# Building the later query and key stacks with TensorE's selection, and reordering the last stage of a transformer layer

## The chip, the cores and the metric

The kernel runs on one Trainium2 chip, on 8 cores that exchange nothing while they run. The metric is the device time in microseconds of the slowest core. Two cores share one of the four batch elements: each owns every second tile of 512 rows, 1,024 rows in all, and computes the keys and values of all 2,048.

## The reference

```python
def attn(x, W_attn, b_attn, W_proj, b_proj):           # x (4, 2048, 256), 16 heads of 16
    q, k, v = split(x @ W_attn + b_attn, 3)
    scores = einsum('bhqd,bhkd->bhqk', q, k) / 4, causal
    return (softmax(scores) @ v) @ W_proj + b_proj
def bitlinear(x, w):                                   # w to -1, 0, 1 by rows, times a scale
    return x @ (ternary(w) * scale).T
def ffn(x, ...):
    h = bitlinear(x, w_fc) + gate * (x @ v.T @ fast_b.T @ u.T)   # hidden 1024
    return bitlinear(relu(h) ** 2, w_proj)
x = x + attn(layernorm(x)); out = x + ffn(layernorm(x))
```

All is float32. The kernel keeps near float32 precision by splitting a number into a high part (rounded to the matmul's fp32r format) and a low part (the rest), and adding three products: high × high, high × low, low × high.

## The kernel before

The program has three stages, and each engine runs its part of one after the other. Nothing schedules at run time: an engine's instructions stand in a fixed order and wait on semaphores.

**First stage (`build_qkv`).** For four chunks of 512 rows: layer norm on VectorE, transposes on TensorE, projections to q, k and v. ScalarE writes the high parts of q and k (L951) into `parts`, a tile that lies over the later `probs` buffer, and VectorE the low parts (L889).

**Stacks.** Attention wants q and k of a head in another layout, called a stack: a group of 64 partition rows (`ROW`) holds one head's 16 dimensions three times (`TERMS` = 48 rows, the parts by `Q_PART` and `K_PART`, so that one matmul adds the three products), then rows of marks (8), then two rows for the negative row maximum. Two such groups (r = 0, 1) stand in the 128 partitions. The early stacks serve the head groups 0 and 1, the later stacks the groups 2 and 3. `LOADS` lists twelve loads (q of two chunks and k of four, early and later); `load_stacks` (L688 to L701) makes each with six DMAs from `parts`, 128 KB each, on SyncE's queue. SyncE issues the early loads but one in the first stage, and at the start of the attention, in this order: the marks of the later stacks, `LOADS[3:6]` (later stacks of query chunk 0 and its keys, 18 DMAs), `store_rows(0)` with `LOADS[8]` and `LOADS[9]` behind it, `store_rows(1)` with `LOADS[10:12]` behind it, and then the stores of the attention.

**Attention (`build_attention`).** Eight tasks: four head groups times two query chunks, chunk 0 first. Each needs its row maxima before its scores: an item of the maxima (`form_max`, L1393) is two or more matmuls into one of two slots of `ps_m`, reduced by VectorE (L1198, L1205, L1209). When the last item of a task is reduced, VectorE makes the negative maximum (`found`), TensorE turns it into rows (L1377), ScalarE copies them to `max_rows` and SyncE stores them into the q stack (`store_rows`, L1053); the task's first scores (L1409) wait for that store. The scores go through a ring of three banks (`ps_s`), ScalarE takes the exponential of each bank into `probs` (L1142), and `values` (L1436) multiplies by v four steps behind. `plan()` writes the whole order as one list of events that every engine walks. The first 28 items (`OPENING`) stand ahead of all scores: ten of task 0, ten of task 1 and eight of task 2, the first on the later stacks. In this opening TensorE adds filling matmuls whose result nobody reads: two behind each item (`ITEM_FILLS`), six before a row transpose, sixteen behind the last item (L347). Exponentials of step 3 overwrite the part of `parts` from which the loads of the second query chunk are read, so ScalarE waits there for `LOADS[6:12]`.

**Last stage (`build_mlp`).** Two chunks of 512 rows. Per chunk TensorE forms eight hidden tiles (first layer, L1700 and after, six matmuls of 512 columns each), ScalarE takes relu and the high part of the square (L1665, L1671), VectorE the full square of tiles 0 to 5 (L1606) and ScalarE that of tiles 6 and 7 (L1676), and GpSimd subtracts to get the low part (L1595, `low_done`). `second_layer(n, i, tiles)` (L1692) multiplies them by the second weights for half i of the rows and waits for each tile's low part. Between the chunks the attention's output of chunk 1 is scaled (`scale_o`), split (`copy_high` on ScalarE, `copy_low` on VectorE), projected (`project`, 12 matmuls each for two halves), added to the residual with its statistics (`residual_of`), normalised and turned (`turn_xn`). Before the change the order on TensorE is: first layer, both projections, `second_layer` half 0, tiles 0 to 2 of half 1, `turn_xn`, the rest of half 1. ScalarE and VectorE handle the output of chunk 1 ahead of hidden tile 6 (`SPLIT`), VectorE adds the residuals at tiles 6 and 7.

Of the kernel before, what the change touches and what calls it, by code (L numbers as in the profile page):

```python
# [43 lines left out]
Q_PART = [0, 1, 0]  # L44
# [83 lines left out]


# [54 lines left out]
def plan():  # L184

    by = maxes_by()
    got = [event for y in range(by[0]) for event in max_events(y)]
# [17 lines left out]
RING_USES = {event: i for i, event in enumerate(event for event in plan() if event[0] in ("bank", "rows"))}  # L205
# [67 lines left out]
class Lead:  # L273
# [17 lines left out]
    def take_rooms(self, nc, ctx, keep):  # L291
# [4 lines left out]
        with ExitStack() as prep:  # L296
            self.late = LateWeights(nc, prep, ctx)
        self.xn, x1 = t.sb("mxn", [P, TT, DIM], side=right), t.sb("x10", [P, TT, DIM], side=right)
# [301 lines left out]
class Shared:  # L600

    def __init__(self, nc, ctx, sems):
# [3 lines left out]
        self.early = Stacks(t, [0, 1], "left")  # L606
        self.probs = t.sb("probs", [P, RING, GH, CH])
# [10 lines left out]
        self.stack_in = {stack: t.sem(f"stack_in{stack[0]}_{stack[1][0]}") for stack in sorted({stack_of(load) for load in LOADS})}  # L618
# [4 lines left out]
        flat_probs = self.probs[:].rearrange("p a b s -> p (a b s)")  # L623
        self.parts, at = [], 0
        for n in range(NKC):
            size = len(tiles_of(n)) * PARTS * CH
            self.parts.append(flat_probs[:, at:at + size].rearrange("p (m a s) -> p m a s", a=PARTS, s=CH).bitcast(F32R))
            at += size
# [19 lines left out]
AFTER_ROWS = {0: [LOADS[8], LOADS[9]], 1: LOADS[10:12]}  # L648
# [38 lines left out]

def load_stacks(sp, sh, load):  # L688
# [3 lines left out]
    n, m = (SHARERS * c, 0) if what == "q" else (c, KD)  # L692
    m += units[0] // 2
# [50 lines left out]
INVERTED, SPLIT = 0, 6  # L744
HALF_FOLLOWS = (6, 7)
ROOT_BEHIND = 7
# [3 lines left out]
def build_qkv(nc, io, keep, scr, sh, sems):  # L750

    with ExitStack() as ctx:
# [6 lines left out]
        w_qkv_in, w_o_in = t.sb("w_qkv_in", [P, KD, 3 * DIM], side="right"), t.sb("w_o_in", [P, KD, DIM], side="right")  # L759
# [155 lines left out]
        def scalar(act):  # L915
# [5 lines left out]

            act.wait_ge(ones_set, 1)
# [24 lines left out]
            def body(n, used, u, left):  # L947
# [7 lines left out]
                if left >= 2:  # L955
                    norm.take_root(act, n + 2)

# [62 lines left out]
def build_attention(nc, io, keep, scr, sh, lead, sems):  # L1020

    with ExitStack() as ctx:
# [18 lines left out]
        def sync(sp):  # L1041
# [82 lines left out]
        def scalar(act):  # L1124
# [4 lines left out]
            def exponentials(s, bank):  # L1129

                if bank == 0:
# [3 lines left out]
                    if s in (0, 3):  # L1135
                        for units in ((0, 1), (2, 3)):

                            act.wait_ge(stack_in[s // 3, units], 16 * STACK)
# [3 lines left out]
                act.activation(probs[:, s % RING, bank], ps_s[:, use % BANKS], ACT.Exp).then_inc(ring_taken, 1)  # L1142

# [678 lines left out]
```

## Time and profile before

| | |
|---|---|
| Runs | 379.78, 380.49, 403.85 us; median 380.49 |
| Profiled execution | 376.63 us; the span of its slowest core (3) 374.9 us |
| Spans of all cores | 363.9 to 374.9 us, mean granted clock 0.936 to 0.953 |
| Busy | TensorE 335.5 us (90%), VectorE 286.5 (76%), ScalarE 216.1 (58%), GpSimd 60.3 (16%) |
| Chain that ended last | TensorE 62%, VectorE 13%, DMA 12% |
| DMA | 24.00 MB, mean 64 GB/s |

The 1.7 us between the profiled execution's time and its span lie around the first and last instruction. On the page PE is TensorE, PEld its weight loads, DVE VectorE, ACT ScalarE, POOL GpSimd, SP SyncE. A line number is that of the kernel before. The granted clock is a share of TensorE's full 2.4 GHz. Several instructions of one line and form that follow each other are merged into one row with their count, and the row's time is that of all of them.

### The profile page before, as it was taken

Reading aid. Unit: us, or ns where it says so; the run is one execution under the profiler, and the core shown is the slowest. Engines: PE = TensorE matmul, PEld = TensorE weight load, DVE = VectorE, ACT = ScalarE, POOL = GpSimd, SP = SyncE. Lnnn points to the kernel's source line nnn. Section 1 sums busy time; section 2 is a strip of 40 time slices with the busy share of each in tenths; the row PEclk is TensorE's granted clock in tenths of the full one; section 3 lists DMA queues with packets and bytes.
Section 4 is the critical chain, followed back from the end, with each engine's and each line's share of the span. In section 5 each row is a group of like instructions: output and inputs, shape, how many; then the busy total and the mean of one; then the engine's idle time right before and its main releaser. Section 6 shows DMA issues by size and latency. Waiting matters only on the chain.

```text
span 374.9 us, 7102 instructions; the slowest of 8 cores (363.9 to 374.9 us)
## 1 busy us (share of the span) xinstructions
PE 335.5 (90%) x2761; PEld 196.7 (52%) x2761; DVE 286.5 (76%) x628; ACT 216.1 (58%) x396; POOL 60.3 (16%) x72
## 2 busy tenths in 40 slices
PE   7598989931999999999999999999999997959995
PEld 2487864520555544454345444444444455839884
DVE  4869849950667799999999999999497835465742
ACT  6663320000025688888888888888875755552570
POOL 5000000000001011210001001000146110272290
PEclk9799999985795799999999999999999999898999
DMA  7869999987292000010000000400174000130101
GB/s 176 194 89 122 135 136 137 104 138 139 53 136 37 1 32 3 31 32 4 30 3 3 31 1 4 123 32 3 23 195 153 0 2 3 49 93 3 56 0 58
DMA packets 19846, 24.00 MB, mean 64 GB/s; under 512 B 6216, under 2 KB 12200, under 8 KB 19652
## 3 DMA queue, kind: packets, MB, share of 16 engines
q1 hardware_dynamic: 19812, 23.54, 33.6%
q8 instruction: 22, 0.36, 0.4%
q14 instruction: 12, 0.10, 0.1%
HBM read 10.57 MB, written 3.33 MB: 37 GB/s over the span
## 4 chain that ended last, share of the span: by engine, by line
PE 62%; DVE 13%; DMA 12%; SPq 6%; ACT 3%; issue 2%; POOLq 1%; POOL 0%; DVEq 0%; ACTq 0%
PE ps_acc L1436 19%; PE ps_s L1409 15%; PE ps_m L1393 9%; DMA ks<-probs 6%; SPq L701 4%; PE ps_acc L347 3%; DMA r_in<-r_scr 2%; DMA w_qkv_in<-in_L_attn_W_attn 2%; PE ps_acc L1692 2%; DVE sums_masked L1205 2%; DVE maxes L1198 2%; DVE xn_t L580 1%; DVE probs L889 1%; PE ps_s L1692 1%; PE ps_m L1468 1%
## 5 line engine op out<-in xcount | busy, mean ns | idle before, releaser
L1142 ACT ACTIVATE probs<-ps_s 128x512 f32<-128x512 f32 x288 | 155.5, 596 | 52.2 <-PE ps_s L1409 48.6
L1198 DVE TENSOR_REDUCE maxes<-ps_m 128x2 f32<-128x1024 f32 x80 | 96.7, 1220 | 19.4 <-PE ps_m L1393 18.8
L1436 PE MATMUL ps_acc<-probs,vs 128*32 128x256 f32 (+1 forms) x1280 | 93.7, 376 | 2.3 <-ACT acc_sb L1165 1.9
L1393 PE MATMUL ps_m<-ks,qs 56*128 56x512 f32 (+3 forms) x416 | 67.7, 369 | 17.1 <-DMA ks<-probs 14.2
L1205 DVE CUSTOM_DVE_ANT_0 sums_masked<-ps_m,window 128x512 f32<-128x512 f32 (+1 forms) x128 | 73.2, 620 | 10.4 <-PE ps_m L1393 8.9
L1409 PE MATMUL ps_s<-qs,ks 58*128 58x512 f32 (+3 forms) x384 | 77.5, 422 | 0.0
L1409 PEld LDWEIGHTS ps_s<-qs,ks 58*128 58x128 f32 x384 | 36.5, 190 | 54.5 <-ACT probs L1142 47.6
L1113 POOL TENSOR_SCALAR_AFFINE_SELECT probs<-probs 128x512 f32<-128x512 f32 x32 | 20.9, 665 | 266.0 <-ACT probs L1142 266.0
L1393 PEld LDWEIGHTS ps_m<-ks,qs 56*128 56x128 f32 x416 | 38.7, 195 | 32.2 <-issue 18.4
L1436 PEld LDWEIGHTS ps_acc<-probs,vs 128*32 128x32 f32 x1280 | 27.0, 109 | 38.8 <-issue 24.5
L1152 ACT CAST max_rows<-ps_s 32x128 fp32r<-32x128 f32 x8 | 2.0, 247 | 50.0 <-PE ps_s L1377 49.9
L1595 POOL TENSOR_TENSOR hid<-square,hid 128x512 fp32r<-128x512 f32 x16 | 24.0, 1522 | 28.1 <-DVE square L1606 24.1
L347 PE MATMUL ps_acc<-w_o 128*128 128x512 f32 x82 | 28.2, 454 | 0.0
L1606 DVE TENSOR_TENSOR square<-relu 128x512 f32<-128x512 f32 x12 | 13.1, 1095 | 7.0 <-ACT relu L1665 6.5
L347 PEld LDWEIGHTS ps_acc<-w_o 128*128 128x128 f32 x82 | 14.2, 202 | 6.8 <-issue 3.5
L227 PE MATMUL ps_qk<-xn_t,w_qkv 128*128 128x512 f32 x24 | 10.9, 453 | 4.8 <-DVE xn_t L580 4.8
L1665 ACT ACTIVATE relu<-ps_s 128x512 f32<-128x512 f32 x16 | 9.5, 596 | 8.2 <-PE ps_s L229 6.7
L228 PE MATMUL ps_s<-mxn_t,w 128*128 128x512 f32 x32 | 12.6, 395 | 0.0
L227 PE MATMUL ps_s<-mxn_t,w 128*128 128x512 f32 x32 | 12.6, 395 | 0.0
L229 PE MATMUL ps_s<-mxn_t,w 128*128 128x512 f32 x32 | 12.6, 395 | 0.0
L951 ACT ACTIVATE probs<-ps_qk,b_qk 128x512 fp32r<-128x512 f32 x12 | 8.0, 684 | 8.0 <-PE ps_qk L229 8.0
L889 DVE SCALAR_TENSOR_TENSOR probs<-ps_qk,b_qk,probs 128x512 fp32r<-128x512 f32 x12 | 8.4, 746 | 4.3 <-ACT probs L951 4.3
(144 smaller groups left out, 393.1 us busy)
## 6 DMA issues: line engine op xcount, KB each, us to landing
ks<-probs SPq DMA_DIRECT2D x48, 128.0 KB, 13.4
qs<-probs SPq DMA_DIRECT2D x24, 128.0 KB, 10.4
x<-in_x SPq DMA_DIRECT2D x4, 512.0 KB, 8.1
o_scr<-acc_sb SPq DMA_DIRECT2D x8, 256.0 KB, 2.3
ks<-k_marks_scr SPq DMA_DIRECT2D x4, 320.0 KB
latent<-in_L_ffn_w_fc SPq DMA_DIRECT2D x1, 1024.0 KB, 6.3
mx<-in_x SPq DMA_DIRECT2D x2, 512.0 KB, 8.2
o_in<-o_scr SPq DMA_DIRECT2D x4, 256.0 KB
```

The lines of the kernel that those rows point to most:

```text
L227: pe.matmul(out, sh, mh, start=start, stop=False)
L347: pe.matmul(bank, w_o[:, 0, 0, 0:P], w_o[:, 0].rearrange("p k d -> p (k d)"), start=True, stop=True, skip_group_check=True)
L701: sp.dma_start(dst.bitcast(F32), tile[r * P // 2:(r + 1) * P // 2, part].bitcast(F32)).then_inc(sh.stack_in[stack_of(load)], 16)
L1113: pool.affine_select(out=tile, in_=tile, compare_op=ALU.is_ge, fill=0.0, base=0, pattern=[[0, GH], [1, P]], channel_multiplier=-1).then_in ...
L1142: act.activation(probs[:, s % RING, bank], ps_s[:, use % BANKS], ACT.Exp).then_inc(ring_taken, 1)
L1198: last = dve.tensor_reduce(most[:, :, p, t, spot], ps_m[:, 2 * slot:2 * slot + 2], AX.X, ALU.max)
L1205: last = dve.tensor_tensor_reduce(sums_masked[:, use % SLOTS, r, 0:width], ps_m[:, 2 * slot + r, 0:width], window[:, windowed(t):windowed( ...
L1393: last = pe.matmul(ps_m[:, 2 * slot + r, col:col + width], stacks.q[c][rows, stacks.at(u, p), tt * P:(tt + 1) * P], stacks.k[rows, stacks. ...
L1409: last = pe.matmul(ps_s[:, place, col:col + width], stacks.k[rows, stacks.at(u, p), j * P:(j + 1) * P], stacks.q[c][rows, stacks.at(u, p), ...
L1436: last = pe.matmul(ps_acc[h * VW:(h + 1) * VW, q0 + a - col:q0 + b - col], vs[:, j, GH * u + h], probs[:, s % RING, h, a:b], start=(s in T ...
L1595: pool.tensor_tensor(hid[:, 1, m], square[:, m], hid[:, 0, m].bitcast(F32), ALU.subtract).then_inc(low_done, 1)
L1606: dve.tensor_tensor(square[:, m], relu[:, m], relu[:, m], ALU.mult).then_inc(dve_squared, 1)
```

## The change

Three things are edited. (1) The later stacks of `LOADS[3:6]` no longer come by DMA. A selection matrix (`turner`, 24 groups of 64 columns, zero but for shifted identities) is built by ScalarE in the first stage, over the room of the loaded weights. For each of 12 turns, one behind each of the first 12 items of the maxima, TensorE multiplies the high and the low parts of q or k by a selection read from it in steps of four words, into a bank of the score ring, and ScalarE copies 48 rows twice into the stack. Behind these 12 items one filling matmul stands instead of two. `Q_PART` changes, so that the high q stands in other places. (2) SyncE issues `LOADS[8:12]` (24 DMAs) at the start of the attention where `LOADS[3:6]` stood, ahead of `store_rows(0)`; no load stands behind a rows store. (3) In the last stage VectorE makes the low parts in place of GpSimd, each one tile behind its square; the scaling, splitting and residuals of the next chunk stand behind all eight tiles on VectorE and ScalarE; on TensorE half 0 of the second layer stands ahead of the projections.

```diff
-Q_PART = [0, 1, 0]
+Q_PART = [1, 0, 0]
 K_PART = [0, 0, 1]
+TURNS = (1 + SHARERS) * GH
...
-    got = [event for y in range(by[0]) for event in max_events(y)]
+    got = [event for y in range(by[0]) for event in max_events(y) + [("turn", y)] * (y < TURNS)]
...
-AFTER_ROWS = {0: [LOADS[8], LOADS[9]], 1: LOADS[10:12]}
+TURNED = [(load, y) for load in LOADS[3:6] for y in range(GH)]
+TURNER_GROUPS, TURNER_ONES = 19, [((1, 3), 0), ((5, 7), 1), ((11, 12), 0), ((15, 16), 1)]
+TURN_FROM = {("q", 0): 0, ("q", 1): 11, ("k", 0): 1, ("k", 1): 9}
...
+def turner_of(sh, what, part, y):
+    first = TURN_FROM[what, part]
+    return sh.turner[:, first:first + 2 * GH].rearrange("p g (d y) -> p y (g d)", y=GH)[:, y]
...
+            def build_turner():
+                act.wait_ge(weights_split, 1)
+                halves = [keep["ident"][:, r * ROW:(r + 1) * ROW].rearrange("p (o s) -> p o s", o=1) for r in range(2)]
+                act.activation(sh.turner[:, 0:TURNER_GROUPS], halves[0].to_broadcast([P, TURNER_GROUPS, ROW]), ACT.Copy,
+                               scale=0.0).then_inc(sh.turner_set, 1)
+                act.wait_ge(sh.turner_set, 1)
+                for (first, end), r in TURNER_ONES:
+                    last = act.copy(sh.turner[:, first:end], halves[r].to_broadcast([P, end - first, ROW]))
+                last.then_inc(sh.turner_set, 1)
...
-            for load in LOADS[3:6]:
+            for load in LOADS[8:12]:
                 load_stacks(sp, sh, load)
             for what, x in PLAN:
                 if what == "rows":
                     store_rows(x)
-                    for load in AFTER_ROWS.get(x, []):
-                        load_stacks(sp, sh, load)
...
+            def take_turned(i):
+                (what, c, units), y = TURNED[i]
+                use = RING_USES["turn", i]
+                act.wait_ge(ring_filled, use + 1)
+                for r in range(2):
+                    rows = slice(ROW * r, ROW * r + TERMS)
+                    dst = sh.later.q[c][rows, y] if what == "q" else sh.later.k[rows, y, c * CH:(c + 1) * CH]
+                    last = act.copy(dst, ps_s[rows, use % BANKS])
+                last.then_inc(ring_taken, 1)
...
+            def turn_part(i):
+                load, y = TURNED[i]
+                n, m = source_of(load)
+                bank = await_bank(RING_USES["turn", i])
+                if i == 0:
+                    pe.wait_ge(sh.turner_set, 2)
+                for part in range(PARTS):
+                    last = pe.matmul(ps_s[:, bank], turner_of(sh, load[0], part, y), sh.parts[n][:, tiles_of(n).index(m), part],
+                                     start=(part == 0), stop=(part == PARTS - 1), skip_group_check=True)
+                last.then_inc(ring_filled, 1)
...
+                    if stack_for(u, c) in stack_in:
+                        pe.wait_ge(stack_in[stack_for(u, c)], 16 * STACK)
+                    else:
+                        pe.wait_ge(ring_taken, RING_USES["turn", TURNS - 1] + 1)
...
-                        fill(pe, keep["w_o"], ps_acc[:], ITEM_FILLS if x + 1 < OPENING else LAST_FILLS)
+                        fill(pe, keep["w_o"], ps_acc[:], 1 if x < TURNS else ITEM_FILLS if x + 1 < OPENING else LAST_FILLS)
...
                     if m < DVE_SQUARES:
                         square_of(n, m)
+                    if m > 0:
+                        low_of(n, m - 1)
+                low_of(n, KH - 1)
+                if n == 0:
+                    scale_o(dve, o_in[1], r_in[1], o_loaded[1], o_scaled, 1)
+                    copy_low(dve, o_t, o_in[1], o_copied, o_split, KD)
                 if more:
+                    for i in range(2):
+                        residual_of(n + 1, i)
...
+                second_layer(n, 0, range(KH))
                 for i in range(2 if n + 1 < NCH else 0):
                     project(pe, lead, keep["w_o"], n + 1, i)
-                second_layer(n, 0, range(KH))
                 second_layer(n, 1, range(TURN_AT))
```

## Rows read from the trace of the kernel before

**Rows 1.** The page, part 1: TensorE's busy time, share, count; then the others.

```profile
PE 335.5 (90%) x2761; PEld 196.7 (52%) x2761; DVE 286.5 (76%) x628; ACT 216.1 (58%) x396; POOL 60.3 (16%) x72
```

**Rows 2.** The list of waits: who waited for whom, total us, times, longest.

```profile
PE ps_m L1393 <- DMA ks<-probs: 14.2, 1, 14.2
```

**Rows 3.** TensorE's timeline of the opening: start, us, instruction [idle before, releaser].

```profile
53.88 0.50 PE L1393 MATMUL ps_m<-ks,qs 56*128 56x512 f32 x2 [1.32 <-DMA qs<-q_marks_scr]
...
68.41 2.12 PE L347 MATMUL ps_acc<-w_o 128*128 128x512 f32 x8
...
92.77 0.79 PE L1393 MATMUL ps_m<-ks,qs 56*128 56x512 f32 x2 [14.15 <-DMA ks<-probs]
...
105.09 3.93 PE L347 MATMUL ps_acc<-w_o 128*128 128x512 f32 x16
108.95 0.51 PE L1409 MATMUL ps_s<-qs,ks 58*128 58x512 f32 x2
```

**Rows 4.** SyncE's timeline: start and length of the issuing, count of DMAs.

```profile
53.54 3.81 SPq L701 DMA_DIRECT2D qs<-probs  x6
57.39 14.47 SPq L701 DMA_DIRECT2D ks<-probs  x12
71.91 2.50 SPq L1053 DMA_DIRECT2D qs<-max_rows  x2
...
101.94 7.51 SPq L701 DMA_DIRECT2D ks<-probs  x12
```

**Rows 5.** L701 between 77 and 80.5 us: issues, and time to landing.

```profile
L701 SPq DMA_DIRECT2D ks<-probs x4: 580/916/1343, 76.6 to 79.5; - x4
...
DMA to landing us min/median/max: 14.0/15.8/16.4
```

**Rows 6.** Two windows: length, busy us by engine, granted clock, DMA share, GB/s.

```profile
115.00:120.00 5.00, 5.00 (x37) 2.78 (x37) 4.06 (x15) 2.17 (x4) 0.99 (x2) 0.50 0.04 8
120.00:125.00 5.00, 5.00 (x36) 2.49 (x34) 2.54 (x5) 2.29 (x5) 0.23 (x1) 0.50 0.01 2
```

**Rows 7.** The page, part 5: busy us, mean ns of one, idle before.

```profile
L1198 DVE TENSOR_REDUCE maxes<-ps_m 128x2 f32<-128x1024 f32 x80 | 96.7, 1220 | 19.4 <-PE ps_m L1393 18.8
```

**Rows 8.** Timelines of ScalarE and VectorE: first stage, and ScalarE in the opening.

```profile
10.14 1.15 ACT L933 CAST w_qkv<-w_qkv_in 128x256 fp32r<-128x256 f32 x2
11.09 0.62 ACT L934 CAST w_qkv<-w_qkv_in 128x512 fp32r<-128x512 f32 x1
...
31.25 1.08 ACT L572 CAST xn_t<-ps_t 128x512 fp32r<-128x512 f32 x2 [0.91 <-PE ps_t L979]
...
32.34 1.41 DVE L889 SCALAR_TENSOR_TENSOR probs<-ps_qk,b_qk,probs 128x512 fp32r<-128x512 f32 x2
...
70.68 0.25 ACT L1152 CAST max_rows<-ps_s 32x128 fp32r<-32x128 f32 x1 [20.60 <-PE ps_s L1377]
```

**Rows 9.** Timelines of TensorE, VectorE, ScalarE and GpSimd in the last stage.

```profile
321.56 0.39 PE L227 MATMUL ps_s<-mxn_t,w 128*128 128x512 f32 x1
...
337.39 0.38 PE L227 MATMUL ps_m<-w_o,o_t 128*128 128x256 f32 x1 [4.47 <-DVE o_t L580]
...
347.14 1.04 PE L425 MATMUL ps_m<-ident,mxn 128*128 128x128 f32 x8
...
350.40 0.40 PE L227 MATMUL ps_s<-mxn_t,w 128*128 128x512 f32 x1
...
334.57 1.34 DVE L341 TENSOR_TENSOR o_in<-o_in,r_in 128x512 f32<-128x512 f32 x2 [2.16 <-DMA r_in<-r_scr]
...
342.14 0.69 DVE L440 TENSOR_TENSOR x<-ps_m,mx 128x512 f32<-128x512 f32 x1 [0.60 <-PE ps_m L229]
...
345.31 1.38 DVE L563 TENSOR_SCALAR mxn<-x,mv_mlp,rstd_mlp 128x256 f32<-128x256 f32 x4
...
363.24 0.61 ACT L1676 ACTIVATE square<-relu 128x512 f32<-128x512 f32 x1
...
355.45 10.68 POOL L1595 TENSOR_TENSOR hid<-square,hid 128x512 fp32r<-128x512 f32 x7 [0.69 <-DVE square L1606]
```

More of the change, by code:

```diff
@@ L202, in plan @@
     return got
-RING_USES = {event: i for i, event in enumerate(event for event in plan() if event[0] in ("bank", "rows"))}
+RING_USES = {event: i for i, event in enumerate(event for event in plan() if event[0] in ("bank", "rows", "turn"))}
 def banks_taken(s):
@@ L606, in __init__ @@
         self.early = Stacks(t, [0, 1], "left")
+        with ExitStack() as room:
+            self.w_qkv_in = Tensors(nc, room, sems).sb("w_qkv_in", [P, KD, 3 * DIM], side="right")
+        self.turner = t.sb("turner", [P, KD * 3 * DIM // ROW, ROW], F32R, side="right")
+        self.turner_set = t.sem("turner_set")
+        with ExitStack() as room:
+            all_parts = Tensors(nc, room, sems).sb("parts", [P, RING * GH * CH], F32R)
         self.probs = t.sb("probs", [P, RING, GH, CH])
@@ L617, in __init__ @@
         self.early_marks, self.late_marks = t.sem("early_marks"), t.sem("late_marks")
-        self.stack_in = {stack: t.sem(f"stack_in{stack[0]}_{stack[1][0]}") for stack in sorted({stack_of(load) for load in LOADS})}
+        self.stack_in = {stack: t.sem(f"stack_in{stack[0]}_{stack[1][0]}") for stack in sorted({stack_of(load) for load in LOADS if load not in LOADS[3:6]})}
         self.l_done, self.v_copied = t.sem("l_done"), t.sem("v_copied")
@@ L626, in __init__ @@
             size = len(tiles_of(n)) * PARTS * CH
-            self.parts.append(flat_probs[:, at:at + size].rearrange("p (m a s) -> p m a s", a=PARTS, s=CH).bitcast(F32R))
+            self.parts.append(all_parts[:, at:at + size].rearrange("p (m a s) -> p m a s", a=PARTS, s=CH))
             at += size
@@ L685, with source_of @@
 STACK = (1 + SHARERS) * len(PLACES)
+def source_of(load):
+    what, c, units = load
+    n, m = (SHARERS * c, 0) if what == "q" else (c, KD)
+    return n, m + units[0] // 2
+def turner_of(sh, what, part, y):
+    first = TURN_FROM[what, part]
+    return sh.turner[:, first:first + 2 * GH].rearrange("p g (d y) -> p y (g d)", y=GH)[:, y]
 def load_stacks(sp, sh, load):
@@ L743 @@
 DVE_SQUARES = 6
-INVERTED, SPLIT = 0, 6
-HALF_FOLLOWS = (6, 7)
-ROOT_BEHIND = 7
+INVERTED = 0
 START_FILLS = 8
@@ L1169, in scalar @@
                     exponentials(*x)
+                elif what == "turn":
+                    take_turned(x)
                 elif what == "rows":
@@ L1507, in tensor @@
                     if x < OPENING:
-                        fill(pe, keep["w_o"], ps_acc[:], ITEM_FILLS if x + 1 < OPENING else LAST_FILLS)
+                        fill(pe, keep["w_o"], ps_acc[:], 1 if x < TURNS else ITEM_FILLS if x + 1 < OPENING else LAST_FILLS)
+                elif what == "turn":
+                    turn_part(x)
                 elif what == "rows":
@@ L1583, in gpsimd @@
         def gpsimd(pool):
-            for n in range(NCH):
-                for m in range(KH):
-                    pool.wait_ge(high_done, KH * n + m + 1)
-                    if m < DVE_SQUARES:
-                        pool.wait_ge(dve_squared, DVE_SQUARES * n + m + 1)
-                    else:
-                        pool.wait_ge(act_squared, (KH - DVE_SQUARES) * n + m - DVE_SQUARES + 1)
-                    pool.tensor_tensor(hid[:, 1, m], square[:, m], hid[:, 0, m].bitcast(F32), ALU.subtract).then_inc(low_done, 1)
+            pass
         def vector(dve):
```

35 lines of the change are left out of this document (19 added, 16 removed).

## The prediction

> **What bounds the kernel now.** The page comes first: over the whole span TensorE is busy 90% [rows 1]. That average hides one stretch, and the list of waits finds it: a single wait of 14.2 us, TensorE standing before a row-maximum matmul (L1393) for a DMA into `ks` [rows 2]. TensorE's timeline places it: item 20 of the maxima, the first that reads the later stacks (units 2 and 3), starts at 92.77 after 14.15 us idle, so TensorE was ready at 78.62 [rows 3]. The first scores come at 108.95, behind sixteen fills from 105.09 [rows 3]. SyncE's timeline shows why: the later stacks' last twelve copies are issued from 57.39 to 71.86, and copies issued a little later need 14 to 16 us to land [rows 4, 5]. The queue is the bound there, not the instruction. Afterwards, from 115 to 125, TensorE is busy all the time at a granted clock of 0.50, 1.2 GHz instead of 2.4 [rows 6]. In the last stage I look for two more waits: 4.47 us before the second projection, and the last low part on GpSimd, which ends at 366.13 (355.45 + 10.68) [rows 9].
>
> **Change 1: selection in place of 18 copies.** Removed: the DMAs of `LOADS[3:6]`. Item 20 then waits for the last of twelve turns, which stands eight items ahead of it, and for the late marks, issued before the copies as now. So the wait of 14.15 us goes.
>
> Added on TensorE: two 512-column matmuls at each of items 0 to 11, against one fill fewer. Eight fills in a row take from 68.41 to 70.37, 0.245 us each [rows 3]. An item now starts about every 1.10 us (0.43 for its matmuls, 0.67 for two fills: the item at 53.88 gives 0.50 with the drain). It becomes 1.10 − 0.245 + 2 × 0.245 = 1.35 us. VectorE's own pace is 1.22 us [rows 7]. So item 12 starts not at 67.98 (its fills at 68.41 less 0.43) but near 53.88 + 12 × 1.37 = 70.3. Unknown is the weight load: the turner is read in steps of four words, and no row has such a load. The nearest rows are ScalarE's: 256 elements per partition written in such steps take 0.58 us (1.15 for two), 512 side by side take 0.62, so twice the time per element [rows 8]. At the low end the load stays hidden behind a matmul and costs nothing; it cannot gain. At the high end it doubles from some 0.19 to 0.38 us, sticks out by 0.14 behind a 0.245 us matmul, 24 × 0.14 = 3.4 us. I take a third, 1 us: hence 71.3, that is 3.3 us behind today.
>
> Rows against a rule: by the rows such a load costs 0 to 3.4 us in all. The Trainium skill (SBUF — State Buffer, Door 1: The DMA port swizzle) says that accesses which each fall in another 16-byte line pay a penalty, and the turner's steps are 16 bytes; it speaks against this change, and would put the sum at the high end of the bound or past it.
>
> Added on ScalarE: 24 copies of 48 × 512 at 0.54 us (1.08 for two such [rows 8]), 13 us. ScalarE is idle there (20.6 us before the one cast at 70.68 [rows 8]); two per item are 1.08 us, under the item's 1.35. Cost nothing; without that cover, three banks would stop TensorE. Building the turner takes at most 2.5 us by the same rows: 1,216 elements, some 1.3 us, and four copies under 0.3. It stands in the first stage ahead of two projections' copies and the cast at 31.25. The cast began after 0.91 idle, so it slips to 32.8 at most, each half 0.54 long; VectorE, which is on the path, is at the projections' low parts from 32.34 to 33.75 and reads the cast only then [rows 8]. Cost nothing.
>
> From item 20 on: the eight items 20 to 27 took 92.77 to 105.09, 12.3 us, three of them at 1.2 GHz (0.79 for two matmuls against 0.50 [rows 3]). Warm and at VectorE's pace they take 8 × 1.22 + 0.6 for one `found` = 10.4. Item 20 starts at 78.62 + 3.3 = 81.9 at worst, less what TensorE wins back as it is quicker than VectorE there (about 1): 80.9. Scores could start at 80.9 + 10.4 + 3.86 of fills = 95.2, low end 93.
>
> **What is late next: the first row maxima.** `store_rows(0)` was issued at 71.91, after 18 copies [rows 4]. Now 24 copies (`LOADS[8:12]`) stand ahead of it on SyncE, and the scores wait for it. In the trace of before, the 24th copy is the last of those of 76.6 to 79.5, which land up to 16.4 us later: 95.9 [rows 5]. Six further copies shared the queue then and are gone; at a full queue's pace, 14.47 us for twelve [rows 4], they were worth 7 us, of which I grant at most 3, as they were issued behind. So the rows land between 93 and 96; I take 96, as the slowest DMA engine sets it. Scores start at 96.2 instead of 108.95: **12.7 us**. The exponentials of step 3 wait for the same 24 copies, landed by then; the twelve copies from 101.94 [rows 4] no longer follow. The later rows stores find an empty queue. The half-clock stretch comes some 4 us after the first scores today; nothing in the edit fills the idle pieces there, so I let it return unchanged.
>
> **Change 2: the last stage.** *Second chunk.* VectorE makes the low part behind each square. One tile costs it 2 × 0.69 (an operation of this size with no GpSimd beside it, at 342.14 [rows 9]) = 1.4 us, the pace of ScalarE and TensorE per tile: it keeps up. The last square on ScalarE ends at 363.85; the low part follows on VectorE, done at 364.6 instead of 366.13. All that is left (second layer, finish, store) hangs on it: **1.5 us**.
>
> *First chunk.* ScalarE no longer holds tile 6 for the o tiles. Its last square comes 13.45 us after the first layer's start (350.40 to 363.85), so at 321.56 + 13.45 = 335.0, the low part at 335.8. TensorE runs `second_layer(0)` in the old gap, to 336.4. VectorE then scales and splits o: scaling began at 334.57 and TensorE went on at 337.39, 2.82 us later [rows 9]; now 335.8 + 2.8 = 338.6. The projection took 4.5 us because the clock fell in it; 24 matmuls at 0.12 are 2.9: 341.5, against 341.87. From the second residual (342.14) to the end of normalising (345.31 + 1.38) are 4.55 us: 341.5 + 4.6 = 346.1, turn at 346.2 against 347.14. Here the cover is gone: of the 44 matmuls that filled this chain, 12 (1.4 us) remain, so TensorE idles 3 us, and behind the turn it starts the next first layer at about 349.2 instead of 350.40: **1.2 us**. Bounds: if the clock falls in that gap, some 3.4 us of work at half speed cost 1.7 (−0.5); if the projection is not cold and the chain shorter, 2.
>
> **Sum.** 12.7 + 1.5 + 1.2 = 15.4 us. The profiled execution took 376.63 (span 374.9 and 1.7 around it): it becomes 361.2. It lies 3.9 us under the median of 380.49, which I carry over: 365.1.
>
> **Rivals.**
> *Earlier.* Rows land at 93 and the half-clock stretch stays away. Ten microseconds busy at 1.2 GHz [rows 6] would take five: 15.4 + 1.5 + 5 = 22, 358.5. For it: TensorE has been busy longer. Against: the idle pieces after the first scores are unchanged.
> *Weights partly in the way or rows late.* Doubled weight loads with no catching up, plus the clock fall in the last stage: 15.4 − 2.4 − 1.7 − 1 = 10.3, 370.
> *Queue no better, no change.* Until 92.77 the queue landed 18 copies in about 36 us (first issued 53.5, moved from 56.5), 2.0 us each, though marks and earlier copies were among them. If six more cost 2.0 each, the rows land at 105: 3.7 + 2.7 = 6.4 us, 374. Against: 24 copies had landed at 95.9.
> *Slower.* The strided weight load. Each of the 24 holds TensorE; the gain is gone when they cost 15.4 + 1 + 1 (slack to 96.2) over today's, 0.73 each, that is a load of near 1 us, five times a plain one. At 1.3 us: 24 × 1.05 = 25 us, 7 to 8 slower, 388. For it: no row shows such a load. Against: ScalarE's rows, a factor of two. This is what the line rule of the Trainium skill (SBUF — State Buffer, Door 1: The DMA port swizzle) would do here if its penalty were that high.
>
> **How the numbers follow.** Forecast (363 to 367) 0.5; earlier 0.17; weights or rows late 0.15; no change 0.1; slower 0.08. A run tells about 2% (7.6 us) from no change. Faster: 0.82, same 0.10, slower 0.08. For 8 in 10 the range takes in the first three: 358 to 372.
>
> **What would show it.** Step by step: the DMA wait at L1393 gone; item 20 near 81; 24 new matmuls at 0.22 to 0.38 us, weight loads at 0.19 or 0.38; first scores near 96, ended by `max_rows` landing; a half-clock stretch 4 us later; turner built within ScalarE's idle time at 28 us; in the last stage no GpSimd, squares at 0.69, a gap of about 3 us before the turn, the last low part 0.8 us behind the last square. Wrong if the rows land past 105, if weight loads near 1 us, or if the time returns as another wait before the exponentials.

## The result, and the profile after

The changed kernel takes 363.84 us (median of four runs, 362.18 to 368.07), where the kernel before, run beside it, takes 380.13. The ratio is 0.9561, with a 95% interval of 0.9516 to 0.9607: 16.3 us less. The forecast was 365.1. Some runs of every kernel come out slower, with cores at a lower granted clock, and the ratios leave them out: here the 403.85 of before and the 368.07, and below two of the four runs of fills_turn_rows (361.65 and 362.25), whose ratio so rests on 352.05 and 353.69. The profiled execution's slowest core is core 3 in both kernels, so it can be followed from one trace to the other.

The page of after, its parts 1, 4 and 2 (busy time; the chain that ended last; the granted clock in 40 slices of the span):

```profile
PE 336.6 (93%) x2773; PEld 200.2 (56%) x2773; DVE 292.2 (81%) x644; ACT 232.0 (64%) x425; POOL 36.6 (10%) x56
...
PE 76%; DVE 16%; ACT 3%; issue 2%; DMA 2%; SPq 0%; DVEq 0%; ACTq 0%
...
PEclk9799999999955999999999999999999998999899
```

TensorE's busy time has hardly moved against [rows 1], and the span is 14.5 us shorter: idle time was taken out, not work of TensorE. DMA made up 12% of the chain before and makes up 2% now. The two slices at 5 are the half-clock stretch behind the first scores, which is still there.

TensorE's timeline of core 3 in the opening (start, us, instruction, and in brackets the idle time before it and its releaser), beside [rows 3]:

```profile
52.02 0.49 PE L1458 MATMUL ps_m<-ks,qs 56*128 56x512 f32 x2
52.45 0.50 PE L350 MATMUL ps_acc<-w_o 128*128 128x512 f32 x1
52.79 0.64 PE L1428 MATMUL ps_s<-parts,turner 128*128 128x512 f32 x2
53.36 0.50 PE L1458 MATMUL ps_m<-ks,qs 56*128 56x512 f32 x2
...
68.26 0.51 PE L1458 MATMUL ps_m<-ks,qs 56*128 56x256 f32 x4
...
78.84 0.50 PE L1458 MATMUL ps_m<-ks,qs 56*128 56x512 f32 x2
...
88.78 3.93 PE L350 MATMUL ps_acc<-w_o 128*128 128x512 f32 x16
92.64 0.51 PE L1474 MATMUL ps_s<-qs,ks 58*128 58x512 f32 x2
```

An item (L1458), one fill (L350) and a turn (L1428) repeat every 1.34 us. Item 12 starts 16.2 us after item 0, item 20 26.8 us after, with no bracket: the wait of 14.2 us [rows 2] is gone, and so is the half clock that stood behind it (0.79 us for the item's matmuls in [rows 3], 0.50 here). The first scores come at 92.64 instead of 108.95, straight behind the sixteen fills.

What the rows of `max_rows` had to wait for, in the list of DMA issues of L724 between 72 and 76 us (the last 4 of the 24 copies) and of L1088 between 75 and 80 (the rows store), to set beside [rows 4, 5]:

```profile
L724 SPq DMA_DIRECT2D ks<-parts x4: 592/876/1526, 71.6 to 74.1; - x4
...
DMA to landing us min/median/max: 15.5/15.7/16.1
...
L1088 SPq DMA_DIRECT2D qs<-max_rows x2: 642/690/737, 75.7 to 76.5; - x2
```

The last copies land at 74.1 + 16.1 = 90.2, the store soon behind them, about 2 us ahead of the scores: close, but not in the way. Over the eight cores the last of the 24 copies lands 37.6 to 39.9 us after item 0, and the scores start at 40.6, so on core 1 less than 1 us is left.

The second chunk's start in the last stage, core 3, beside [rows 9]:

```profile
324.60 0.39 PE L229 MATMUL ps_m<-w_o,o_t 128*128 128x256 f32 x1 [1.74 <-DVE o_t L583]
327.52 1.59 PE L1763 MATMUL ps_acc<-w,hid 128*128 128x256 f32 x12
...
332.40 1.09 PE L428 MATMUL ps_m<-ident,mxn 128*128 128x128 f32 x8 [3.29 <-DVE mxn L566]
333.25 4.14 PE L1763 MATMUL ps_acc<-w,hid 128*128 128x256 f32 x20
337.22 0.40 PE L229 MATMUL ps_s<-mxn_t,w 128*128 128x512 f32 x1
```

The 4.47 us ahead of the projection became 1.74, and 3.29 us stand ahead of the turn instead. The twenty matmuls behind the turn take 4.14 us, where twelve took 1.59: the clock has fallen.

The span of core 3 from one landmark to the next. All stage times below run between first starts of matmuls in the traces; the 200th of the values' matmuls is counted from 0, and the end is that of the span. The recorded expectations put the last stage's end 0.3 us earlier: their 24.1 and 22.8, for example, are 24.4 and 23.1 here.

| Core 3 | before | after | difference |
|---|---|---|---|
| Start to item 0 of the maxima | 53.9 | 52.0 | −1.9 (no edit is known to cause it; in after it varies from 51.2 to 55.6 between cores) |
| Item 0 to first scores | 55.1 | 40.6 | −14.5 |
| First scores to the 200th values matmul | 40.3 | 43.2 | +2.9 |
| To the last stage's first layer | 172.3 | 171.8 | −0.5 |
| First layer of chunk 0 to that of chunk 1 | 28.84 | 29.55 | +0.7 |
| To the end | 24.46 | 23.15 | −1.3 |
| Span | 374.9 | 360.4 | −14.5 |

### The profile page after: what moved, and what is told of

It reads as the page before. It is cut to its first block, busy times and chain, and to the rows that moved or that the text cites. A ratio compares the mean times of both kernels' runs of the same rounds, so it can differ in the third digit from the quotient of the medians.

```text
span 360.4 us, 7140 instructions; the slowest of 8 cores (354.9 to 360.4 us)
## 1 busy us (share of the span) xinstructions
PE 336.6 (93%) x2773; PEld 200.2 (56%) x2773; DVE 292.2 (81%) x644; ACT 232.0 (64%) x425; POOL 36.6 (10%) x56
## 4 chain that ended last, share of the span: by engine, by line
PE 76%; DVE 16%; ACT 3%; issue 2%; DMA 2%; SPq 0%; DVEq 0%; ACTq 0%
PE ps_acc L1501 21%; PE ps_s L1474 16%; PE ps_m L1458 11%; PE ps_acc L350 5%; DVE sums_masked L1253 2%; PE ps_acc L1763 2%; DMA w_qkv_in<-in_L_attn_W_attn 2%; PE ps_s L231 2%; PE ps_s L229 2%; PE ps_s L230 2%; PE ps_s L1428 2%; DVE xn_t L583 1%; DVE parts L910 1%; PE ps_m L1533 1%; PE ps_m L1530 1%
## 5 line engine op out<-in xcount | busy, mean ns | idle before, releaser
L1501 PE MATMUL ps_acc<-probs,vs 128*32 128x256 f32 (+1 forms) x1280 | 95.0, 381 | 2.3 <-ACT acc_sb L1211 1.9
L1458 PE MATMUL ps_m<-ks,qs 56*128 56x512 f32 (+3 forms) x416 | 67.1, 368 | 2.1 <-DVE maxes L1253 0.8
L1474 PEld LDWEIGHTS ps_s<-qs,ks 58*128 58x128 f32 x384 | 36.6, 192 | 55.0 <-ACT probs L1176 48.0
L1501 PEld LDWEIGHTS ps_acc<-probs,vs 128*32 128x32 f32 x1280 | 27.5, 110 | 40.1 <-issue 25.3
L1458 PEld LDWEIGHTS ps_m<-ks,qs 56*128 56x128 f32 x416 | 39.0, 197 | 14.1 <-issue 5.5
L350 PE MATMUL ps_acc<-w_o 128*128 128x512 f32 x70 | 23.7, 436 | 0.0
L350 PEld LDWEIGHTS ps_acc<-w_o 128*128 128x128 f32 x70 | 11.9, 187 | 6.2 <-issue 2.9
L1675 DVE TENSOR_TENSOR hid<-square,hid 128x512 fp32r<-128x512 f32 x16 | 10.8, 686 | 3.5 <-ACT square L1743 3.5
L1663 DVE TENSOR_TENSOR square<-relu 128x512 f32<-128x512 f32 x12 | 8.3, 693 | 5.7 <-ACT relu L1732 4.9
L984 ACT ACTIVATE parts<-ps_qk,b_qk 128x512 fp32r<-128x512 f32 x12 | 7.9, 684 | 6.9 <-PE ps_qk L231 6.9
L910 DVE SCALAR_TENSOR_TENSOR parts<-ps_qk,b_qk,parts 128x512 fp32r<-128x512 f32 x12 | 8.4, 746 | 4.1 <-ACT parts L984 4.1
L1198 ACT CAST max_rows<-ps_s 32x128 fp32r<-32x128 f32 x8 | 2.0, 248 | 14.3 <-PE ps_s L1438 14.2
```

Source lines behind the costliest of these rows:

```text
L350: pe.matmul(bank, w_o[:, 0, 0, 0:P], w_o[:, 0].rearrange("p k d -> p (k d)"), start=True, stop=True, skip_group_check=True)
L910: dve.scalar_tensor_tensor(parts[n][:, i, 1], ps_qk[:, m], keep["b_qk"][:, m:m + 1], parts[n][:, i, 0].bitcast(F32), ALU.add, ALU.subtract ...
L1458: last = pe.matmul(ps_m[:, 2 * slot + r, col:col + width], stacks.q[c][rows, stacks.at(u, p), tt * P:(tt + 1) * P], stacks.k[rows, stacks. ...
L1474: last = pe.matmul(ps_s[:, place, col:col + width], stacks.k[rows, stacks.at(u, p), j * P:(j + 1) * P], stacks.q[c][rows, stacks.at(u, p), ...
L1501: last = pe.matmul(ps_acc[h * VW:(h + 1) * VW, q0 + a - col:q0 + b - col], vs[:, j, GH * u + h], probs[:, s % RING, h, a:b], start=(s in T ...
```

## The experiments

The same four stages in every run; each entry is the lowest to the highest of the eight cores in the profiled execution, a core apart from the rest in brackets. The ratio is to the kernel before, on the same chip.

| Kernel | item 0 → scores | scores → 200th values | chunk 0 → chunk 1 | chunk 1 → end | slowest span | ratio and interval |
|---|---|---|---|---|---|---|
| before | 48.4–56.5 | 39.0–40.5 | 28.6–29.3 | 24.4–24.5 | 374.9 | |
| after | 40.6 | 38.2–43.2 | 28.1 or 29.6 | 23.1–23.5 | 360.4 | 0.9561 [0.9516, 0.9607] |
| stacks_only | 40.6 (43.4) | 39.0–42.8 | 28.4–28.9 (30.5) | 24.4–24.5 | 362.5 | 0.9617 [0.9487, 0.9747] |
| last_stage_only | 47.2–57.8 | 39.1–42.0 | 28.0–28.1 (32.1) | 23.1 (24.9, 25.1) | 376.9 | 1.0015 [0.9974, 1.0056] |
| plain_turner | 40.5–40.6 (41.3, 41.7) | 40.3–43.5 | 28.1–30.5 | 23.1–23.2 | 362.7 | one run, 364.51 us |
| low_on_gpsimd | 40.6 (47.8) | 39.0–43.5 | 30.3–33.3 | 24.4–25.0 | 371.5 | one run, 373.25 us |
| score_fills | 40.6–40.8 (42.1) | 36.8–36.9 | 28.1–32.1 | 23.1–24.9 | 357.4 | 0.9428 [0.9366, 0.9489] |
| last_fills0 | 36.7–41.0 | 38.7–43.0 | 28.1–32.1 | 23.1–23.5 | 359.2 | one run, 360.98 us |
| early_rows0 | 36.6–36.7 | 41.3–45.4 | 28.1–32.4 | 23.1–23.6 | 359.5 | one run, 361.32 us |
| turn_at6 | 40.6 | 38.2–43.5 | 27.4–27.5 (28.7) | 23.2–24.2 | 359.8 | 0.9494 [0.9431, 0.9558] |
| fills_and_turn | 40.6 | 36.9 | 27.4–27.6 | 23.2–24.4 | 354.5 | 0.9463 [0.9375, 0.9552] |
| fills_turn_rows | 36.6–36.7 | 37.7–38.1 | 27.4–27.7 (28.6) | 23.2–24.0 | 350.3 | 0.9346 [0.9239, 0.9453] |
| gap_fills | 40.6 (42.1) | 36.9 | 27.4–27.5 (28.8 twice) | 23.2–23.6 | 356.4 | 0.9412 [0.9334, 0.9489] |
| gap_fills_rows | 36.6–36.7 | 37.6–38.2 | 27.4–27.5 (28.8) | 23.2–23.5 | 352.1 | 0.9325 [0.9276, 0.9374] |

Two things hide in the first column. In stacks_only, low_on_gpsimd, score_fills and gap_fills one core (7, 5, 0 and 5) ran 3.4 to 17.1 us at half clock from within 2 us of item 0 on, after it had waited 1.6 to 3.0 us for the marks of its q stack, and paid 1.5 to 7.2 us. Each time it is the slowest core of that run, so the slowest spans of these four are partly this. No core of before or last_stage_only falls so early, but none waits there for more than 1.3 us either, and a core of stacks_only that had waited 2.2 us kept its clock: whether the changed opening plays a part is open. In plain_turner two cores (41.3 and 41.7) waited 0.7 and 1.0 us for `max_rows`, behind the sixteen fills.

**The stacks alone.** The changed kernel with the last stage of before (the edit in words, as it is long; so too in the next run).

```diff
-def build_mlp(...): # that of the changed kernel
+def build_mlp(...): # that of the kernel before, with its INVERTED, SPLIT, HALF_FOLLOWS, ROOT_BEHIND
```

> The changed kernel with the last stage of the kernel before (low parts on GpSimd, projections ahead of the second layer). Theory: the gain sits in the opening, so nearly all of it stays: item 0 to the first scores 40.6 us on every core, last stage as before (28.6 to 28.8 us between the first layers of the chunks, 24.1 from there to the end); time about 2 us over the changed kernel, some 14 us under the kernel before (ratio 0.962). Rival, the last stage carries a large share (it was forecast at 2.7 us, the half-clock stretch took part of the opening's gain): then this run gains 10 us or less.

Measured: 0.9617, an interval that takes in 0.9561. The opening's 40.6 us are there on seven cores. The theory held (0.962): the gain is that of the first two edits together, and what the last stage adds to it can't be told from the total.

**The last stage alone.** The kernel before with the changed `build_mlp`.

```diff
-def build_mlp(...): # that of the kernel before
+def build_mlp(...): # that of the changed kernel, with its TURN_AT
```

> The kernel before with the last stage of the changed one. Theory: only the second chunk gains 1.3 us (24.1 to 22.8 us from its first layer to the end); the first chunk stays within 1 us of 28.8 (28.1 where the clock holds, 29.6 where it falls while TensorE waits for the normalised rows). Ratio 0.993 to 0.998. Rival: the two parts need each other, and alone it gains nothing or loses.

Measured: 1.0015, against a forecast of 0.993 to 0.998, and at most 1.0 us of gain by the interval, although six cores' tails are 1.3 us shorter and seven cores' first chunks some 0.6. The profiled run shows what can cover such a gain: the slowest core (1) is the one with the longest stretch from item 0 to the scores, which varies by 10.6 us between the cores (47.2 to 57.8), and three cores lost more to their clock than the edit gives. Two windows of the last chunk, from 0.3 us after its start (length, TensorE busy, granted clock, DMA share, GB/s), first core 4, then core 0:

```profile
349.60:374.20 24.60, 20.36 (x112) 0.82 0.10 33
...
347.00:369.80 22.80, 18.73 (x112) 0.98 0.10 35
```

The same 112 matmuls are busy 1.6 us longer where the granted clock averaged 0.82, and this core's tail, 24.9 us, is longer than the 24.4 of before the edit.

**Plain weight loads.** The selections are read side by side instead of in steps of four words; the stacks then hold other numbers.

```diff
-    return sh.turner[:, first:first + 2 * GH].rearrange("p g (d y) -> p y (g d)", y=GH)[:, y]
+    return sh.turner[:, first:first + 2].rearrange("p g s -> p (g s)")
```

> The changed kernel, but TensorE reads 128 neighbouring columns of the turner instead of columns in steps of four words, so the later stacks of the first query chunk hold other numbers. Theory: a strided weight load costs 0.31 instead of 0.19 us, and the pair of turning matmuls 0.57 instead of 0.49, so an item takes 1.26 instead of 1.34 us, VectorE's pace of 1.22 then bounds, and item 12 starts 1.0 us sooner. Rival: the strides are hidden, and nothing moves (under 0.3 us).

The groups of L1428 in after (core 3; loads, then matmuls: ns lowest/median/highest), and the loads of the experiment (core 5):

```profile
L1428 PEld LDWEIGHTS ps_s<-parts,turner x24: 307/309/313, 52.6 to 67.7; 128*128 128x128 f32 x24
L1428 PE MATMUL ps_s<-parts,turner x24: 394/398/403, 52.8 to 67.9; 128*128 128x512 f32 x24
```

```profile
L1428 PEld LDWEIGHTS ps_s<-parts,turner x24: 187/188/189, 55.0 to 70.1; 128*128 128x128 f32 x24
```

A strided load takes 309 ns, 1.65 times a plain one, inside the bound of the prediction. But with plain loads item 12 starts 16.17 us after item 0 instead of 16.23, and item 20 26.76 instead of 26.81. So the theory (1.0 us sooner) missed and its rival held: of 24 × 121 ns only 0.06 us reach the time, as the load of 309 ns runs beside a matmul of 394. The 1 us that the sum took for it was not there.

**The low parts back on GpSimd.** All else as after.

```diff
-                    if m > 0:
-                        low_of(n, m - 1)
+            # GpSimd's loop over the tiles as in the kernel before
```

> The changed kernel, but GpSimd makes the low parts again; the order of TensorE, ScalarE and VectorE stays as changed. Theory: the second chunk's 1.3 us come from VectorE's quicker last low part alone, so from its first layer to the end it takes 24.1 us again; the first chunk's second layer waits for GpSimd's last low part (about 2 us later than VectorE's), and the chunk takes 29.5 us or more. Rival: the order on TensorE gave the gain, and both chunks stay at the changed kernel's times.

TensorE's timeline in the first chunk of core 3, and GpSimd's row:

```profile
322.05 0.74 PE L1770 MATMUL ps_s<-w,hid 128*128 128x256 f32 x4 [0.93 <-POOL hid L1662]
323.73 0.74 PE L1770 MATMUL ps_s<-w,hid 128*128 128x256 f32 x4 [0.94 <-POOL hid L1662]
```

```profile
311.68 11.99 POOL L1662 TENSOR_TENSOR hid<-square,hid 128x512 fp32r<-128x512 f32 x7 [0.69 <-DVE square L1673]
```

A low part takes 12.0 / 7 = 1.7 us on GpSimd, so `second_layer(0)`, now ahead of the projections, waits 0.9 us for a tile: the shortest first chunk is 2.2 us longer than after's (30.3 against 28.1), and the tail 1.3, as forecast. The new order needs the new engine. The run's total says little of it, as its slowest core lost 7.2 us in the opening. VectorE's squares show the other side of it (page of after, part 5):

```profile
L1675 DVE TENSOR_TENSOR hid<-square,hid 128x512 fp32r<-128x512 f32 x16 | 10.8, 686 | 3.5 <-ACT square L1743 3.5
...
L1663 DVE TENSOR_TENSOR square<-relu 128x512 f32<-128x512 f32 x12 | 8.3, 693 | 5.7 <-ACT relu L1732 4.9
```

A square took 1,095 ns before, with GpSimd beside it, takes 693 now, and 1,098 again in this run with GpSimd back, so eight low parts at 686 cost VectorE less than they seem to. The Trainium skill (SBUF — State Buffer, Who interferes with whom) has VectorE instructions with two SBUF inputs contend with GpSimd's that read SBUF; the trace agrees.

**Fills among the first scores.** Two more filling matmuls at each item between the first scores and the first values, for the half-clock stretch.

```diff
+SCORE_FILLS = 2
...
+                    if OPENING <= x and not begun:
+                        fill(pe, keep["w_o"], ps_acc[:], SCORE_FILLS)
```

> The changed kernel with two filling matmuls behind each item of the maxima between the first scores and the first values (about six items). Theory: the half-clock stretch of 7 to 20 us behind the first scores comes from TensorE's idle pieces just ahead of it (1.4 us idle in the 5.5 us from 93 to 98.5 on core 3); filled, the clock stays at full speed: first scores to the 200th of the values' matmuls in 36 us on all cores instead of 38 to 43, and the slowest core ends 3 to 5 us sooner, ratio to the kernel before about 0.945. Rival: the clock falls for what comes after (many small matmuls), so the stretch stays and the fills cost 0.5 to 1 us.

Windows of core 3, TensorE alone: after, from the first scores on; then the same of the experiment:

```profile
93.00:98.50 5.50, 4.13 (x31) 0.97 0.00 0
98.50:119.00 20.50, 20.13 (x152) 0.51 0.01 3
119.00:136.00 17.00, 16.90 (x202) 1.00 0.06 18
```

```profile
95.70:102.00 6.30, 6.30 (x37) 1.00 0.00 0
102.00:122.50 20.50, 20.34 (x230) 1.00 0.05 17
```

In the kernel before the same stretch of core 3 was shorter:

```profile
113.00:126.50 13.50, 13.45 (x91) 0.51 0.16 21
```

In after TensorE idles 1.4 of the first 5.5 us, and then runs 20.5 us at 1.2 GHz although it is busy 98% of them. With the idle pieces filled no core falls there, and scores to 200th values take 36.8 to 36.9 on all eight (36 was forecast). In 20.5 us 230 matmuls fit instead of 152. The ratio of 0.9428 stands apart from after's interval. Not all of it is kept in the profiled run: its first and last chunks take 29.9 and 23.6 us in the mean of the cores, against after's 28.7 and 23.2, with 6.8 us of half clock in the first chunk on five cores. What the idle pieces are, after's timeline shows: TensorE ahead of VectorE's reduction.

```profile
94.79 0.51 PE L1458 MATMUL ps_m<-ks,qs 56*128 56x512 f32 x2 [0.41 <-DVE maxes L1253]
...
96.08 0.50 PE L1458 MATMUL ps_m<-ks,qs 56*128 56x512 f32 x2 [0.55 <-DVE maxes L1257]
```

So filling these pieces is enough to keep the clock up. Whether it is the idle time or the kind of work that counts is not told apart, as the fills bring both more busy time and larger matmuls. What the stretch costs goes with its length: in after 38.2 us where it is 6.8 long (core 5), 39.1 at 10.2, 40.3 at 13.7, 41.9 at 17.1, 42.8 to 43.2 at 20.5 (cores 1, 3 and 7).

**Without the sixteen fills.** How late are the rows?

```diff
-WARM_FILLS, FIRST_FILLS, ITEM_FILLS, LAST_FILLS = 18, 8, 2, 16
+WARM_FILLS, FIRST_FILLS, ITEM_FILLS, LAST_FILLS = 18, 8, 2, 0
```

> The changed kernel without the sixteen filling matmuls ahead of the first scores. Theory: the row maxima landed 1.8 us ahead of the scores (90.8 against 92.6), so with 3.9 us of fills gone the scores wait for them and come 1.8 us sooner, ended by the DMA of max_rows; item 0 to the first scores 38.8 us. Rival: nothing waits for the rows and all 3.9 us are won (36.7). Where the clock goes is open.

Three cores start the scores 36.7 to 37.0 us after item 0. The other five wait 2.0 to 4.2 us for the rows and start at 38.8 to 41.0; core 6:

```profile
94.03 0.80 PE L1474 MATMUL ps_s<-qs,ks 58*128 58x512 f32 x2 [4.20 <-DMA qs<-max_rows]
```

The mean of the eight is 38.7, by the theory 38.8, but it is made of cores that wait and cores that don't. The rows are the next bound, up to 4 us behind the end of the items, and the fills of after happen to cover them.

**The rows ahead of the loads.** The same kernel without the sixteen fills, and `store_rows(0)` no longer stands behind 24 copies.

```diff
-            for load in LOADS[8:12]:
-                load_stacks(sp, sh, load)
...
+                    for load in {0: LOADS[8:10], 1: LOADS[10:12]}.get(x, []):
+                        load_stacks(sp, sh, load)
```

> As the run without the sixteen fills, but SyncE issues the store of the row maxima ahead of the loads of the second query chunk, as the kernel before did (12 loads behind the first store, 12 behind the second). Theory: the rows land by 80, so all 3.9 us of the fills are won at the first scores (36.7 us from item 0), but the last twelve loads land at about 100, and the exponentials of step 3 wait up to 3 us for them. Rival, the load order is indifferent: first scores as in the run without fills, at 38.8.

All cores now start 36.6 to 36.7 us after item 0: it was the order on SyncE's queue. This is also the order of the kernel before, so the selection alone gives the opening's gain, and the earlier loads of the change are not needed for it. But scores to 200th values grow to 41.3 to 45.4, though ScalarE's exponentials of core 3 never wait for the last copies, for which the theory had put up to 3 us. Two windows of core 3:

```profile
88.50:93.40 4.90, 2.99 (x22) 0.97 1.06 124
93.40:113.90 20.50, 20.27 (x149) 0.51 0.26 30
```

TensorE idles 1.9 of 4.9 us there, and the half-clock stretch follows. Of the 4.0 us won ahead of the scores 1.8 are lost behind them in the mean of the cores, and the profiled span is 0.9 us under after's, less than runs differ.

**The turn behind six tiles.** Twelve more matmuls of half 1 stand ahead of the turn.

```diff
-TURN_AT = 3
+TURN_AT = 6
```

> The changed kernel with six instead of three tiles of the second layer's second half ahead of the turn of the normalised rows. Theory: TensorE idled 3.3 us ahead of the turn and had 20 matmuls behind it (4.1 us at half clock on core 3) that held the next first layer; with 8 behind it the first layer starts when the split rows are there: 27.1 us between the first layers of the chunks instead of 28.1 (clock kept) or 29.6 (clock fallen), end 1 to 2.5 us sooner, ratio to the kernel before about 0.951. Rival: the normalising chain on VectorE shifts with it, or TensorE's later turn gives the gain back: no change.

TensorE's timeline, core 3:

```profile
326.19 3.02 PE L1763 MATMUL ps_acc<-w,hid 128*128 128x256 f32 x24
...
331.07 1.10 PE L428 MATMUL ps_m<-ident,mxn 128*128 128x128 f32 x8 [1.86 <-DVE mxn L566]
331.93 1.20 PE L1763 MATMUL ps_acc<-w,hid 128*128 128x256 f32 x8
333.73 0.50 PE L229 MATMUL ps_s<-mxn_t,w 128*128 128x512 f32 x1 [0.61 <-DVE mxn_t L583]
```

The gap shrinks from 3.29 to 1.86 us, the clock holds (8 matmuls in 1.20 us), and the next first layer starts 27.4 to 27.5 us after the first on seven cores, instead of 28.1 or 29.6. The cost is a new wait of 0.61 for the split of the turned rows, and a last chunk that is longer by 0.3 us in the mean (23.5 against 23.2), so that of 1.1 us between the chunks 0.7 remain. The ratio's interval overlaps after's: the stage is shown, the total is not.

**Together.** Four combinations; gap_fills adds eight fills ahead of the turn to fills_and_turn, and gap_fills_rows has every edit.

```diff
+SCORE_FILLS = 2
+GAP_FILLS = 8
-TURN_AT = 3
+TURN_AT = 6
...
+                    fill(pe, keep["w_o"], ps_h[:, 0], GAP_FILLS)
```

The first, fills_and_turn, has SCORE_FILLS and TURN_AT. The second, fills_turn_rows, has early_rows0's edits as well.

> Both winning edits on the changed kernel: two fills behind each item between the first scores and the first values, and six tiles of the second half ahead of the turn. Theory: they are independent, 36.9 us from the first scores to the 200th value and 27.4 us between the first layers; ratio to the kernel before 0.943 - 0.006 = about 0.937. Rival: the gain of the fills and that of the turn are the same clock time counted twice, and the ratio stays at 0.943.

Measured 0.9463: the opening and the first chunk are as in the two single runs, but the total, forecast at 0.937, can't be told from that of score_fills (0.9428). On five cores (0, 1, 2, 4 and 6) the clock fell for 3.4 us at the border of the chunks, and their tails take 24.0 to 24.4 us; core 0, from 0.3 us after the start of its tail:

```profile
327.30:351.40 24.10, 19.84 (x112) 0.92 0.10 34
```

> The same, with the sixteen fills ahead of the first scores taken out and the row stores ahead of the loads of the second query chunk. Theory: item 0 to the first scores 36.7 instead of 40.6 us on every core, and the two fills per item keep the clock up behind them, so 3 to 4 us more: ratio about 0.928. Rival: without the sixteen fills the clock falls already ahead of the first scores (it did at 94 on the run without them) and the half-clock stretch gives the 3.9 us back: ratio 0.937 or worse.

Measured 0.9346. With the idle pieces filled, the earlier rows do pay: 36.6 and 37.7 to 38.1 instead of 40.6 and 36.9, so 3 us of the 4 remain. The interval [0.9239, 0.9453] takes in the forecast of 0.928 and the rival's 0.937; the stages decide for the theory.

> The kernel with fills in the scores and six tiles ahead of the turn, and eight more filling matmuls right ahead of the turn of the normalised rows (2.0 us, in a gap of 1.9 us). Theory: TensorE's idle pieces between the chunks are what lets the clock fall in the last stage on some cores; filled, no core shows half clock between the first layers (27.4 us on all), slowest core 0 to 2 us sooner than without. Rival: the fall comes from the earlier waits (for the o tiles), or the fills delay the turn by some tenths: no gain.

Measured 0.9412. No core falls at the border of the chunks, and the mean tail is 23.3 us instead of 23.9; core 0, the same window:

```profile
327.50:350.50 23.00, 18.84 (x112) 0.97 0.11 35
```

On cores 2 and 4 the clock fell between 318 and 324 us, at the 1.74 us wait for `o_t`, which these fills don't cover, and their first chunks take 28.8. By the ratio the fills ahead of the turn are unproven.

> All four edits: two fills per item in the first scores, six tiles ahead of the turn with eight fills behind them, row stores ahead of the loads and no sixteen fills. Theory: the gains add, 36.6 us to the first scores, 38 from there to the 200th value, 27.4 between the first layers (28.8 on a core whose clock falls at the wait for the o tiles), 22.9 to the end without the half clock that raised it to 23.2 to 24.1 on some cores; slowest core's span near 349.5, ratio about 0.930. Rival: the slowest core is set by the o tiles' wait, and the ratio equals that without the gap's fills, 0.935.

Measured 0.9325 [0.9276, 0.9374], 353.50 us (352.34 to 356.77) against 380.12. Its interval lies wholly below after's: this version is faster than both kernels. Against fills_turn_rows it decides nothing: 0.930 and the rival's 0.935 both lie in it.

## Why the prediction came out where it did

Point by point, by its own steps:

- **The wait at the later stacks, the turned item, the weight load.** The wait went. A turned item was forecast at 1.37 us and takes 1.34. The strided load was bounded by 0 and 3.4 us in all; 1 us was taken, nearly 0 was right. The rule that was weighed there, the Trainium skill (SBUF — State Buffer, Door 1: The DMA port swizzle), has each access that crosses to a new 16-byte line pay a penalty. That fits the slower load (309 ns against 188), but the trace does not agree with a sum at the high end: the cost is hidden.
- **From item 20 to the scores.** Forecast 41.3 us from item 0 without the rows (53.88 to 95.2); it is 40.6.
- **The rows of `max_rows`.** This step failed. They were put at 93 to 96, 96 was taken, and the scores were made to wait for them. The 24 copies land at 90.2. Counted from item 0 that is 38.2 us against 42: six copies fewer share the queue, for which I granted at most 3 of 7 us and, taking 96, in the end none. That the 3.8 us are those six copies is likely, but no run takes out only them. So the scores follow the fills and not the rows, and the opening term, 12.7, is 14.5 on this core: 1.0 of the difference is the rows, 0.7 the items ahead of them. The mean over the cores is 52.9 before and 40.6 after, 12.3: the slowest cores were those whose copies landed last, so they gain more than the others.
- **"I let it return unchanged."** This step failed too. The half-clock stretch returned at the same place but grew on core 3 from 13.6 to 20.5 us, and +2.9 us came with it, over the eight cores +1.0 in the mean. score_fills shows that fills in the idle pieces ahead of it keep it away. What fixes its length is open.
- **Second chunk of the last stage.** Forecast 1.5; measured 1.3 on seven cores and 1.0 on core 0. Last square to last low part is 0.8 us, as forecast.
- **First chunk.** Counted from the first layer's start, the low part of tile 7 ends at 14.2 us (14.2 forecast), the projection starts at 16.9 (17.0) and ends at 19.9 (19.9), the normalising ends at 24.7 (24.5), and the gap is 3.29 (3). The chain was right to 0.2 us; the size of its end was not: from the turn to the next first layer 3.0 us were forecast, and they took 3.4 where the clock held and 4.8 on core 3. Where the clock held, 28.1 against 28.6 to 28.8 gives 0.5 to 0.7 (1.2 forecast). Where it fell (cores 3, 5 and 7) 29.6 stands instead, the bound that the prediction put at −0.5 and that measured −0.7 on core 3.

So 12.7 + 1.5 + 1.2 = 15.4 was forecast, and core 3 gives 14.5 + 1.3 − 0.7 − 2.9 = 12.2, with 2.3 us more from ahead of item 0 and the middle, which no edit explains. Against the forecast the opening gave 1.8 more, the first chunk 1.9 less and the stretch behind the scores 2.9 less. On the profiled execution that is 362.18 us against a forecast of 361.2. The step from there to the median failed as well: 3.9 us were carried over, and in after the two are 1.7 apart. The total came near because these misses went opposite ways, and because of the 2.3: that is luck, and not the sum. Of the rivals, "weights or rows late" loses its weights to plain_turner and its rows to the landing at 90.2, though in plain_turner two cores did wait for them, while its clock fall came on three cores; "no change" and "slower" by the ratio. "Earlier" was half right: the rows did land sooner, but its other half, the stretch that stays away, took the fills of score_fills.

**Open.** Whether the idle time or the kind of matmul lets the clock fall behind the first scores. Why the stretch is 6.8 us on one core and 20.5 on three others of the same run. Whether the turn at six tiles and the fills ahead of it move the total, as their intervals overlap those without them.

## What to carry to other kernels

A wait for a queue is worth more than its mean on one core says: eight cores that don't speak to each other took 48 to 57 us for the same stretch, the slowest set the time, and work moved from the queue to engines with room made it 40.6 on all. When a long wait goes, look at the clock behind it before counting the gain: fillers in idle pieces of half a microsecond took the ratio from 0.956 to 0.943 here, and the earlier scores (no sixteen fills, rows ahead of the loads) kept 3 of their 4 us once those pieces were filled, and 2 without. A gap that lost its covering work is where to put what work is left (turn_at6).

## What the runs showed of the hardware

- TensorE kept at 1.2 GHz while busy 98% of the time for 20.5 us (152 matmuls), and the 17 us behind them, busy alike, ran at 2.4; the fall came after 5.5 us in which it idled 1.4.
- A weight load read in steps of four words takes 309 ns against 188, and behind matmuls of 512 columns 24 of them cost 0.06 us.
- With the wait for the same 18 copies in it, the stretch from item 0 to the scores varied from 48.4 to 56.5 us over the cores of one execution; without it, in after, it is equal to 0.1 us on all eight.
- A VectorE product of two SBUF inputs of 128x512 took 1,095 ns while GpSimd subtracted beside it and 693 ns without.
